# Scan tower: a third fed step in every unit, and the low half of the inputs formed on TensorE

**Trace summary.** The page is one execution under the profiler, slowest core; times in us unless marked ns, Lnnn a source line. Parts: engine busy times, 40 slices in busy tenths (PEclk is TensorE's granted clock), DMA queues, the critical chain, the costliest instruction groups (busy, mean ns, idle before and its releaser), DMA issues.

```text
span 610.2 us, 6316 instructions
## 1 busy us (share of the span) xinstructions
PE 448.4 (73%) x1786; PEld 173.1 (28%) x1786; DVE 539.0 (88%) x524; ACT 328.4 (54%) x454; POOL 484.3 (79%) x231
## 2 busy tenths in 40 slices
PE   4579886676877668776758677666679726999995
PEld 2246322221222223222212222222244213233432
DVE  5656978899999999999999999999998999689684
ACT  1348877486557547755854686476744522222121
POOL 5432659989979997997999799889968966466881
PEclk9997996888788697879788886978779866899998
DMA  7712947997987899799879989997987879048001
GB/s 111 41 55 73 226 119 210 231 240 203 227 210 192 245 199 238 187 242 217 191 219 220 226 198 250 211 196 201 238 212 188 220 184 233 21 101 193 2 1 35
DMA packets 34182, 106.90 MB, mean 175 GB/s; under 512 B 6384, under 2 KB 8432, under 8 KB 34032
## 3 DMA queue, kind: packets, MB, share of 16 engines
q1 hardware_dynamic: 33648, 106.11, 72.5%
q0 software_dynamic: 512, 0.53, 2.6%
HBM read 89.32 MB, written 8.91 MB: 161 GB/s over the span
## 4 chain that ended last, share of the span: by engine, by line
DVE 27%; issue 27%; PE 23%; POOL 10%; DMA 5%; ACT 5%; DVEq 1%; SPq 1%; POOLq 0%; ACTq 0%
DVE u L1359 13%; PE u L1929 8%; DVE arena L1377 6%; POOL arena L686 6%; DVE arena L1373 3%; DMA stack<-lo 2%; PE y L1730 2%; DMA arena<-dl_hbm 1%; PE p_bank L1546 1%; POOL arena L507 1%; POOL arena L658 1%; PE u L1756 1%; ACT arena L1013 1%; DMA arena<-in_table,idx_u 1%; POOL arena L502 1%
## 5 line engine op out<-in xcount | busy, mean ns | idle before, releaser
L686 POOL TENSOR_TENSOR arena<-arena 128x1024 f32<-128x1024 f32 x128 | 301.0, 2365 | 39.8 <-DVE arena L1377 29.2
L1377 DVE TENSOR_TENSOR_SCAN arena<-arena,u 128x1024 f32<-128x1024 f32 x112 | 256.1, 2287 | 17.6 <-ACT arena L1013 6.2
L1013 ACT ACTIVATE arena<-arena,a_cur 128x1024 f32<-128x1024 f32 x110 | 125.8, 1147 | 102.4 <-DMA arena<-dl_hbm 102.1
L1756 PE MATMUL u<-stack,sel 128*128 128x512 f32 x216 | 103.7, 567 | 98.4 <-DVE arena L1377 83.0
L1359 DVE TENSOR_TENSOR u<-u,arena 128x1024 f32<-128x1024 f32 x112 | 135.3, 1208 | 4.5 <-PE u L1573 3.0
L1756 PEld LDWEIGHTS u<-stack,sel 128*128 128x128 f32 x216 | 41.1, 225 | 187.2 <-DVE arena L1377 136.6
L1730 PE MATMUL y<-arena,cst 128*32 128x512 f32 x512 | 81.5, 726 | 12.7 <-POOL arena L686 12.7
L1929 PE MATMUL u<-arena 128*64 128x512 f32 x256 | 59.3, 607 | 1.0 <-DVE arena L1499 1.0
L721 POOL TENSOR_TENSOR arena<-arena 128x1024 f32<-128x1024 f32 x12 | 28.3, 2363 | 14.1 <-PE u L1929 14.1
L692 POOL TENSOR_TENSOR arena<-arena 128x1024 f32<-128x1024 f32 x16 | 37.9, 2372 | 1.5 <-DMA arena<-uu_hbm 1.4
L1373 DVE TENSOR_TENSOR_SCAN arena<-u,arena 128x1024 f32<-128x1024 f32 x16 | 36.4, 2273 | 0.0
(11 more groups left out here) (378 smaller groups left out, 696.0 us busy)
## 6 DMA issues: line engine op xcount, KB each, us to landing
arena<-dl_hbm SPq DMA_DIRECT2D x126, 512.0 KB, 5.7
arena<-uu_hbm SPq DMA_DIRECT2D x16, 512.0 KB, 6.9
arena<-x_hbm SPq DMA_DIRECT2D x16, 512.0 KB, 11.9
dl_hbm<-arena SPq DMA_DIRECT2D x8, 512.0 KB, 4.7
stack<-hi SPq DMA_DIRECT2D x16, 256.0 KB, 6.9
stack<-lo SPq DMA_DIRECT2D x16, 256.0 KB, 8.2
uu_hbm<-arena SPq DMA_DIRECT2D x7, 512.0 KB, 5.0
wraw<-in_wpack SPq DMA_DIRECT2D x4, 385.5 KB
```

The costliest lines, as they stand in the source:

```text
L686: nc.gpsimd.tensor_tensor(hst[t % H_RING], hst[t % H_RING], crep[unit[1]], ALU.mult).then_inc(hc_done, 1)
L1013: nc.scalar.activation(decay, dta[t % A_RING], ACT.Exp, scale=a_cur[:, g:g + 1]).then_inc(dta_ready, 1)
L1377: nc.vector.tensor_tensor_scan(hst[s % H_RING], dta[s % A_RING], u_pair[s % 2][:, :], 0.0, ALU.mult, ALU.add).then_inc(scan_done, 1)
L1756: last = nc.tensor.matmul(u_pair[t % 2][:, half * H:(half + 1) * H], sel[:, SEL + g * P:SEL + (g + 1) * P], stack[b][:, o:o + H], start=Tr ...
```

**Timings so far.**

| what | before |
|---|---|
| time, median of three (lowest to highest) | 611.24 us (609.41 to 611.54) |
| the profiled execution's own time | 612.03 us |
| its span | 610.2 us |
| busy VectorE (DVE) | 539.0 us, 88% |
| busy GpSimd (POOL) | 484.3 us, 79% |
| busy TensorE (PE) | 448.4 us, 73% |
| busy ScalarE (ACT) | 328.4 us, 54% |
| transfers | 106.90 MB |

**Computes.**

```python
xi = jax.nn.silu((xc + convb[None, :, None]).transpose(0, 2, 1))
dbc = xi @ xproj.T
delta = jax.nn.softplus(dbc[..., :DTR] @ dtw.T + dtb)
Bm = dbc[..., DTR:DTR + N]
Cm = dbc[..., DTR + N:]
dA = jnp.exp(delta[..., None] * A)
bx = (delta * xi)[..., None] * Bm[:, :, None, :]
def step(h, t):
    da, b_, c = t
    h = da * h + b_
    return (h, jnp.einsum('bdn,bn->bd', h, c))
y = ys.transpose(1, 0, 2) + Dp * xi
return y * jax.nn.silu(z) @ outw.T
```

**Modification.**

- Every unit but the last gets step 11 as a fed step, so (0, 0) has one and (0, 1) to (3, 0) have three; (3, 1) keeps its four.
- From the second unit on, GpSimd no longer makes `lo = uu - hi`, and no transfer moves `hi` and `lo` into `stack`. ScalarE copies u into the high half of `stack` (one copy for each 64 channels), TensorE forms u minus the high half in PSUM (four products a side), and ScalarE copies that into the low half (two copies a side).
- Of u, only the 32 rows that fed steps read are stored to `uu_hbm`, by two transfers.
- The work of preparation moves between slots: `dl` from slot 6 to 7, `uu` from 7 to 10, B from 11 to 6 and 7, the gate's product from 7 to 8, C from 12 and 13 to 10 and 11. A fed input is asked for four slots ahead, behind the step's decay in the queue, and multiplied two slots ahead, where step 7 had three.
- In the first unit the slots of preparation are dealt anew in the same way, and in the last unit the spreading of the first scores is put behind the products of the token layer.

The diff, cut to its core (the counters that follow the new numbers are left out, and so are the last two points):

```diff
...
-FED, FED_LAST = (3, 7), (3, 7, 11, 15)
+FED, FED_LAST = (3, 7, 11), (3, 7, 11, 15)
...
 def fed_steps(unit):
     if isinstance(unit[0], int) and unit == (0, 0):
-        return ()
+        return FED[2:]
     return FED_LAST if isinstance(unit[0], int) and unit == (BLOCKS - 1, 1) else FED
...
+FED_ROWS = 96
...
+        minus = sb("minus", [D, 3 * D], F32R)
...
             b, w = unit[1], unit_no(unit)
-            if s == 6:
+            if s == 7:
                 eng.wait_ge(dt_log, w + 1)
                 eng.wait_ge(dl_stored, 16 * w)
                 ops.tensor_tensor(dl, dl, scr_c, ALU.add).then_inc(dt_made, 1)
-            if s == 7:
+            if s == 10:
                 eng.wait_ge(dt_made, w + 1)
-                if not (isinstance(w, int) and w == 1):
-                    eng.wait_ge(uu_stored, 16 * (w - 1))
+                eng.wait_ge(uu_stored, 32 * w)
                 ops.tensor_tensor(uu, dl, xi[b], ALU.mult).then_inc(u_made, 1)
-            if s == 10:
-                eng.wait_ge(hi_made, w + 1)
-                if not (isinstance(unit[0], int) and w == 0):
-                    eng.wait_ge(stack_moved, 64 * w)
-                ops.tensor_tensor(lo[:, :], uu, hi[:, :].bitcast(F32), ALU.subtract).then_inc(lo_made, 1)
+        def first_low(eng, ops):
+            eng.wait_ge(hi_made, 1)
+            ops.tensor_tensor(lo[:, :], uu, hi[:, :].bitcast(F32), ALU.subtract).then_inc(lo_made, 1)
...
-                for f in (3, 4):
-                    if cur is not None and s + f in fed_steps(cur) and f == (3 if s + f == FED[0] else 4):
-                        n, g = step_no(cur, s + f), group_of(s + f)
-                        sp.wait_ge(hc_summed, n + 1 - H_RING)
-                        sp.dma_start(hst[(s + f) % H_RING],
-                                     uu_hbm[cur[1], g * GR:(g + 1) * GR, :].unsqueeze(0).to_broadcast([NS, GR, T])) \
-                            .then_inc(uu_spread[fed_turn(cur, s + f)[0]], 16)
                 if unit is not None:
                     n, b = step_no(unit, t), unit[1]
                     if isinstance(n, int) and n == 2:
...
                     sp.dma_start(dta[t % A_RING],
                                  dl_hbm[b, g * GR:(g + 1) * GR, :].unsqueeze(0).to_broadcast([NS, GR, T])) \
                         .then_inc(dl_spread[t % A_RING], 16)
+                into, f = (cur, s + 4) if s + 4 < STEPS else (nxt, s + 4 - STEPS)
+                if into is not None and f in fed_steps(into):
+                    n, g = step_no(into, f), group_of(f)
+                    sp.wait_ge(hc_summed, n + 1 - H_RING)
+                    sp.dma_start(hst[f % H_RING],
+                                 uu_hbm[into[1], g * GR:(g + 1) * GR, :].unsqueeze(0).to_broadcast([NS, GR, T])) \
+                        .then_inc(uu_spread[fed_turn(into, f)[0]], 16)
...
-                if s == 7:
+                if s == 8:
                     sp.wait_ge(dt_made, w + 1)
                     sp.dma_start(dl_hbm[b], dl).then_inc(dl_stored, 16)
-                if s == 9:
+                if s == 12:
                     store_inputs(unit)
-                if s == 10:
-                    move(hi, hi_made, stack_moved, unit, 0)
-                if s == 12:
-                    move(lo, lo_made, stack_moved, unit, 1)
             def store_inputs(unit):
-                sp.wait_ge(u_made, unit_no(unit) + 1)
-                sp.dma_start(uu_hbm[unit[1]], uu).then_inc(uu_stored, 16)
-            def move(src, made, moved, unit, k):
                 b, w = unit[1], unit_no(unit)
-                sp.wait_ge(made, w + 1)
+                sp.wait_ge(u_made, w + 1)
+                sp.dma_start(uu_hbm[b, FED_ROWS:P - 2 * GR], uu[FED_ROWS:P - 2 * GR, :]).then_inc(uu_stored, 16)
+                sp.wait_ge(dl_stored, 16 * w + 16)
+                sp.dma_start(uu_hbm[b, P - 2 * GR:P], uu[P - 2 * GR:P, :]).then_inc(uu_stored, 16)
...
-                for f in (2, 3):
-                    if cur is not None and s + f in fed_steps(cur) and f == (2 if s + f == FED[0] else 3):
-                        k, turn = fed_turn(cur, s + f)
-                        pool.wait_ge(uu_spread[k], 16 * turn)
-                        nc.gpsimd.tensor_tensor(hst[(s + f) % H_RING], hst[(s + f) % H_RING], brep[cur[1]], ALU.mult) \
-                            .then_inc(fed, 1)
+                if cur is not None and s + 2 in fed_steps(cur):
+                    k, turn = fed_turn(cur, s + 2)
+                    pool.wait_ge(uu_spread[k], 16 * turn)
+                    nc.gpsimd.tensor_tensor(hst[(s + 2) % H_RING], hst[(s + 2) % H_RING], brep[cur[1]], ALU.mult) \
+                        .then_inc(fed, 1)
...
+                    for part_, sign in enumerate((0.0, -1.0, 0.0)):
+                        nc.scalar.activation(minus[:, part_ * D:(part_ + 1) * D], cst[0:D, IDN:IDN + D], ACT.Copy,
+                                             scale=sign)
...
+                for kind, dst, half, src, at in ((K_B, brep[b], 0, low_bank, 7), (K_B, brep[b], 1, low_bank, 8),
+                                                 (K_C, crep[b], 0, p_bank, 11), (K_C, crep[b], 1, p_bank, 12)):
+                    if s == at:
+                        act.wait_ge(prep_mm, prep_no(unit, kind, half))
+                        nc.scalar.copy(dst[:, half * H:(half + 1) * H], src[:, :]).then_inc(prep_read, 1)
                 if s == 9:
-                    act.wait_ge(u_made, w + 1)
-                    act.wait_ge(stack_moved, 64 * w)
-                    act.wait_ge(lo_made, w)
-                    nc.scalar.copy(hi[:, :], uu).then_inc(hi_made, 1)
-                    if isinstance(i, int) and unit == (BLOCKS - 1, 1):
-                        act.preload_act_table_set(SILU)
-                        silu_of_gate(unit)
-                        act.preload_act_table_set(LN_EXP)
-                if s == 8:
                     for half, src in enumerate((low_bank, p_bank)):
                         act.wait_ge(prep_mm, prep_no(unit, K_Z, half))
                         nc.scalar.copy(sz[b][:, half * H:(half + 1) * H], src[:, :]).then_inc(prep_read, 1)
-                for kind, dst, half, at in ((K_B, brep[b], 0, 12), (K_B, brep[b], 1, 12), (K_C, crep[b], 0, 13),
-                                            (K_C, crep[b], 1, 14)):
-                    if s == at:
-                        act.wait_ge(prep_mm, prep_no(unit, kind, half))
-                        nc.scalar.copy(dst[:, half * H:(half + 1) * H], prep_bank[half][:, :]).then_inc(prep_read, 1)
+                if s in (12, 13):
+                    side = s - 12
+                    act.wait_ge(u_made, w + 1)
+                    nc.scalar.copy(stack[b][0:D, side * T:(side + 1) * T], uu[side * D:(side + 1) * D, :]).then_inc(hi_made, 1)
+                if s in (14, 15):
+                    side = s - 14
+                    act.wait_ge(prep_mm, prep_no(unit, K_LO, side))
+                    for half in range(2):
+                        at = side * T + half * H
+                        kept = nc.scalar.copy(stack[b][D:2 * D, at:at + H],
+                                              (low_bank, p_bank)[side][half * D:(half + 1) * D, :])
+                    kept.then_inc(prep_read, 1)
+                if s == 10 and isinstance(i, int) and unit == (BLOCKS - 1, 1):
+                    act.preload_act_table_set(SILU)
+                    silu_of_gate(unit)
+                    act.preload_act_table_set(LN_EXP)
...
-                if s == 7:
+                if s in (6, 7):
+                    half = s - 6
+                    if b == 0:
+                        pe.wait_ge(wx_in, 16 * i + 16)
+                    product(prep_no(unit, K_B, half), low_bank[:, :], wraw[:, XB:XB + P], xi[b][:, half * H:(half + 1) * H],
+                            1 if half or isinstance(i, int) and i == 0 else 2)
+                if s == 8:
                     if b == 0:
                         pe.wait_ge(wz_scaled, 2 * i + 2)
                     for half, dst in enumerate((low_bank, p_bank)):
-                        gate_product(unit, half, dst, 1 if half == 0 and isinstance(i, int) and i == 0 else 2)
-                if s == 11:
-                    if b == 0:
-                        pe.wait_ge(wx_in, 16 * i + 16)
-                    for half, dst in enumerate(prep_bank):
-                        product(prep_no(unit, K_B, half), dst[:, :], wraw[:, XB:XB + P], xi[b][:, half * H:(half + 1) * H],
-                                1 if half == 0 and b and is_last(unit) else 2)
-                if s in (12, 13):
-                    half = s - 12
-                    product(prep_no(unit, K_C, half), prep_bank[half][:, :], wraw[:, XC:XC + P],
-                            xi[b][:, half * H:(half + 1) * H])
+                        gate_product(unit, half, dst, 1 + half)
+                if s in (10, 11):
+                    half = s - 10
```

(97 more changed lines are left out.)

**Outcome.** Faster: a run takes 0.67% less time than it did.

The change takes 606.37 us (median of six, 604.96 to 609.01) against 611.33 us for the kernel before in the same comparison (609.41 to 614.06). The ratio is 0.9933, with a 95% interval of 0.9911 to 0.9956: faster by about 4 to 5 us, where 9 were forecast. The profiled executions have spans of 604.8 and 610.2 us.

A forecast was written before the change was run, and what follows sets the result against it. The prediction took VectorE to set the time in the units, its instructions following almost without a gap. 611.2 - 9.2 (multiplies) + 0.5 (new waits) = 602.5 us, with a range of 598.5 to 608.0.

The forecast's parts named there:

- 7 x 1.31 = 9.2 us, all of it on the path that sets the end: VectorE, units (0, 0) to (3, 0): one step each becomes fed and loses its multiply, 1.31 us a unit.
- GpSimd's load stays near 50.6 to 51.0 us of 55: GpSimd, per unit: gains a multiply of 2.37 us and gives back a low half of 2.37 us.
- still fits: GpSimd's load against a unit shrunk to about 53.4 us: it fits with some 2.5 us to spare.
- the strongest way to a slower kernel: GpSimd late, VectorE waiting 2.37 us at step 11 plus 1.2 at the seam: 627 us; slower by over 0.5%: 0.06.
- 1.2 us a unit at the seam: Slower case, seven units: another 1.2 us where the low half goes through TensorE and ScalarE.
- room: TensorE, busy 38 to 40 us of 55: gets four products a side, loses two, and can take them.
- for small new waits: Allowance of 0.5 us added to the whole kernel's forecast time.

**Why the prediction was right for the multiplies and wrong for the waits.**

It forecast 602.5 us: 611.2 us less 9.2 us of multiplies taken off VectorE, and half a microsecond on top for new waits. The direction was right; the size was not: 606.4 us were measured.

**The main cause of the outcome.** The third fed step saves VectorE its seven multiplies, and about half of that is given back at the seams, where a unit ends and the next begins. GpSimd's new multiply of 2.36 us makes its product of step 11 late; TensorE stands 1.33 to 1.86 us in its queue for that product, with the products that form the low half and the spread of step 15 behind it; and VectorE waits 0.8 to 1.8 us for that spread in each of five units, 6.5 us with one wait at step 0. Two runs show it from both ends. With only TensorE's order changed, so that the sum which needs that product stands behind the spread of step 15, the kernel took 601.5 us instead of 606.4 (median of six; an earlier timing of four lay from 599.7 to 608.9 us, with VectorE's waits in the five units at 0.2 us). With only GpSimd's multiply cut to 8 of its 1024 columns, it took 602.1 us. Both are near the 602.0 us that the forecast had before its half microsecond for waits. With the two products fewer that form the low half in slot 13, or with these products behind the spread, step 15 no longer waited either, but the steps behind it did, and the kernel took 608.9 and 615.9 us.

**"7 x 1.31 = 9.2 us, all of it on the path that sets the end": right for the work, wrong for the path.** VectorE's multiplies fell from 112 to 105, 135.3 to 127.1 us busy. But in the five units in the middle, the second to the sixth, the distance from unit to unit fell only from 55.05 to 54.80 us (275.23 and 273.98 us for five), where 1.31 us each were forecast. With everything of the change but the third fed step the five units took 273.41 us and the kernel 609.3: in that stretch the third fed step gained nothing, because it brought 6.5 us of waits with it. The gain in the whole time comes mostly from outside the middle: of the 5.4 us between the profiled spans 0.7 lie before it, 1.2 in it and 3.5 behind it.

**GpSimd's load stays near 50.6 to 51.0 us of 55 and "still fits": the step that failed.** The load was right as an average, 50.9 and 52.1 us of 55 after, and said nothing of when the work is due. The change puts the fed input of step 11 and the inputs of the next unit between the products of steps 8, 9 and 10, without a gap from 264.2 to 275.8 us, so the product of step 11 ends 6.1 us after its scan. Without the third fed step it ended at 274.5, before TensorE had spread step 14 (275.6) and asked for it. GpSimd's lateness was named as the strongest way to a slower kernel, but at the wrong place: it was looked for at the fed input of step 11, for which VectorE never waited, and not at the product of step 11, which TensorE waits for. That slower case also had 1.2 us a unit at the seam, put down to the low half going by way of TensorE and ScalarE. The 1.3 us a unit that were measured are close to it by luck, for without the third fed step the same low half cost no wait at all.

**TensorE is busy 38 to 40 us of 55 and so has "room": the same error on the next engine.** Its room lies elsewhere in the unit. In slots 13 to 15 it has two half sums, two sets of low products and two spreads, and a queue that is worked off in order. The Trainium skill, "PSUM — Partial Sum Buffer", section "Engine vs sequencer instructions", says that matmuls start and complete in program order; the traces agree, the spread of step 15 starting at 280.44, as the low products end (the last began at 279.67 and took 0.84 us), though VectorE was done with step 13, the last thing the spread needs, when it began step 14 at 276.71.

**0.5 us "for small new waits": mis-sized.** In the five units the waits went from 1.8 to 6.5 us. Old ones went too: with the rest of the change and two fed steps the five units run without any wait of VectorE, so the rest of the change, the low half by way of TensorE and ScalarE among it, is good for about 1.8 us there (275.23 against 273.41 us).

**What stays open.** TensorE's clock has a part in it. In the seams of the change it stood at 1.2 GHz while TensorE worked off what had piled up, and in the fourth unit the half sum and the low products took 1.93 and 1.98 us behind the wait and 1.06 and 1.08 us later, at 2.4 GHz. The low clock also came without the wait for GpSimd: low products of 1.98 us stand in one of five seams without the third fed step, in two with the multiply cut and in three with the sum moved (second timing). With TensorE's order as in the change, two such seams show what it costs alone. Without the third fed step the half sum and the low products took 1.94 and 1.98 us in one seam, and VectorE did not wait; with the multiply cut, the clock at 0.50 from 216 to 224 us, it waited 0.35 and 0.71 us in another. So the low clock alone cost from nothing to 1.1 us a seam, and its share of the 6.5 us is not known, as no run set the clock by itself. The Trainium skill, "TensorE: Matmul & The Clock Gate", section "What's actually happening", says that the slow state is the default one and that activity releases it; the run with two products left out behind the wait agrees in four of its five seams, for there the clock stayed at 1.2 GHz some 3.5 us longer than in the change. Nor was the wait of 4.2 us in the first unit tried, where, by the trace, B's and the gate's products stand in line for one PSUM buffer ahead of the spread; the kernel before had waits of about the same sum in that unit.

**What to carry to other kernels.**

An engine that is busy 93% of a unit has no room that an average shows: ask at which instruction its backlog is largest, and who waits for that one. Where an in-order queue holds an urgent instruction behind one that waits for a late engine, change the order before the work: moving one half sum was worth about 5 us here, while leaving out two products gained nothing. And when work is taken off the engine that sets the time, walk through one unit with the new durations, slot by slot, for each of the engines that feed it.

**What the runs showed of the hardware that had not been expected.**

Less work did not take less time. With two products fewer behind TensorE's wait for GpSimd, the clock stayed at 1.2 GHz some 3.5 us longer in four of five seams. In the fourth unit's the remaining low products took 1.91 instead of 1.08 us, and the spread of step 0 started 8.5 us after the wait had ended, against 7.9 us with the two products in place. In the first of the five it was the other way, 9.0 against 10.0 us. That the missing products are what kept the clock low fits the four seams, but no run shows it by itself.
